# A graph attention layer: softmax divided after the turn, node marks made ahead, and smaller variance groups at the end

## The edit

The softmax no longer divides in the layout with one span per partition. TensorE turns the unnormalised weights and the denominators, and VectorE takes the reciprocal of the turned denominators (128 partitions, 16 to 32 elements, instead of 16 to 32 partitions, 128 elements) and multiplies by it where it had only copied. One multiplication per batch falls away and one turn per batch is added. The marks of groups 1 to 3 are made ahead of the loop, with two buffers for the one-hot matrices and with the banks of A for their counts. From tile 368 on the variance groups are of four tiles instead of eight (tiles 384 to 390 keep their groups).

```diff
-CALM = (2, 3, 4, 5, 6, 7, 8, 9, 10, 11, 11, 12, 15, 16)
-BRISK = (1, 2, 2, 3, 3, 4, 5, 6, 6, 7, 7, 8, 11, 12)
+CALM = (2, 3, 4, 5, 6, 7, 8, 9, 10, 11, 14, 15, 16)
+BRISK = (1, 2, 2, 3, 3, 4, 5, 6, 6, 7, 10, 11, 12)
 PACE = [None] + [BRISK] * 5 + [CALM] * (NB - 6)
 DONE = [-1] + [first_use(START[k]) - LEAD_M - PACE[k][-1] for k in range(1, NB)]
...
-VGROUPS = [(t, VAR) for t in range(0, 336, VAR)] + [(t, VAR // 2) for t in range(336, 384, VAR // 2)]
-VGROUPS += [(384, 4), (388, NT - 388)]
+VGROUPS = [(t, VAR) for t in range(0, 336, VAR)] + [(t, VAR // 2) for t in range(336, 368, VAR // 2)]
+VGROUPS += [(t, 4) for t in range(368, 388, 4)] + [(388, NT - 388)]
...
+        def counts(m):
+            bank = A[m % 2] if m < EARLY_MARKS else pC
+            return bank[0:MR_ROWS, 0:LOW]
+
...
             def count_edges(m):
 
                 pe.wait_ge(s_hot, 2 * (m + 1))
+                if m >= EARLY_MARKS:
+                    pe.wait_ge(s_has, m)
+                elif m >= 2:
+                    pe.wait_ge(s_edges_of, m - 1)
+                for i in range(MS):
+                    mm = pe.matmul(counts(m), hot_high[:, m % 2, i, :, :], hot_low[:, m % 2, i, :],
+                                   start=(i == 0),
+                                   stop=(i == MS - 1), skip_group_check=True)
+                mm.then_inc(s_count, 1)
+
+            def spread_counts(m):
+
+                pe.wait_ge(s_edges_of, m + 1)
                 if m:
                     pe.wait_ge(s_has, m)
-                for i in range(MS):
-                    mm = pe.matmul(counts, hot_high[:, i, :, :], hot_low[:, i, :], start=(i == 0),
-                                   stop=(i == MS - 1), skip_group_check=True)
-                mm.then_inc(s_count, 1)
-
-            def spread_counts(m):
-
-                pe.wait_ge(s_edges_of, m + 1)
                 pe.matmul(has, edges_of[0:MR_ROWS, :, :], own_tile[0:MR_ROWS, :], start=True, stop=True,
                           skip_group_check=True).then_inc(s_spread, 1)
 
...
-            def turn_alphas(k):
-                pe.wait_ge(s_alpha, k + 1)
+            def turn_back(k):
                 n = BATCHES[k]
-                pe.transpose(pS[:, P:P + n], alpha[0:n, :], ident[0:n, 0:n]).then_inc(s_alphaT, 1)
+                pe.wait_ge(s_exp, k + 1)
+                pe.wait_ge(s_denom, k + 1)
+                pe.transpose(turned_weights(k), w[0:n, :], ident[0:n, 0:n])
+                pe.transpose(turned_denoms(k), denom[0:n, :], ident[0:n, 0:n]).then_inc(s_turned_back, 1)
...
                 mark_banks()
+                turn_scores(0)
                 count_edges(0)
-                spread_counts(0)
-                turn_scores(0)
-                turn_alphas(0)
+                for m in range(EARLY_MARKS):
+                    if m + 1 < EARLY_MARKS:
+                        count_edges(m + 1)
+                    spread_counts(m)
+                turn_back(0)
                 for g in range(need(0) + 1):
                     aggregate(g)
                 for t in range(NT):
                     m, slot = t // MT + 1, t % MT
-                    if slot == COUNT_SLOT and m < NM:
+                    if slot == COUNT_SLOT and EARLY_MARKS <= m < NM:
                         count_edges(m)
-                    if slot == SPREAD_SLOT and m < NM:
+                    if slot == SPREAD_SLOT and EARLY_MARKS <= m < NM:
                         spread_counts(m)
...
                     if part == "recip":
-                        dve.wait_ge(s_soft, done + 7)
-                        dve.reciprocal(rdenom[rows, :], denom[rows, :]).then_inc(s_soft, 1)
-                    if part == "alpha":
-                        dve.wait_ge(s_soft, done + 8)
-                        dve.tensor_tensor(alpha[rows, :], w[rows, :], rdenom[rows, :], ALU.mult)\
-                            .then_inc(s_alpha, 1)
+                        dve.wait_ge(s_turned_back, k + 1)
+                        dve.reciprocal(rdenom[:, 0:BATCHES[k]], turned_denoms(k)).then_inc(s_recip, 1)
 
             def columns(k):
 
-                dve.wait_ge(s_alphaT, k + 1)
-                dve.tensor_copy(alpha_col[:, START[k]:START[k + 1]], pS[:, P:P + BATCHES[k]])\
-                    .then_inc(s_ready, 1)
+                dve.wait_ge(s_recip, k + 1)
+                dve.tensor_tensor(alpha_col[:, START[k]:START[k + 1]], turned_weights(k),
+                                  rdenom[:, 0:BATCHES[k]], ALU.mult).then_inc(s_ready, 1)
...
                 hot(0)
-                place_edges(0)
-                mark_nodes(0)
+                for m in range(EARLY_MARKS):
+                    if m + 1 < EARLY_MARKS:
+                        hot(m + 1)
+                    place_edges(m)
+                    mark_nodes(m)
                 scores(range(SCORED_BEFORE, SCORED_BEFORE + 4))
                 softmax(0, "z", "leaky", "runmax", "segmax", "shifted")
                 scores([SCORED_BEFORE + 4])
-                softmax(0, "runsum", "segsum", "denom", "recip", "alpha")
+                softmax(0, "runsum", "segsum", "denom")
                 scores([SCORED_BEFORE + 5])
+                softmax(0, "recip")
                 columns(0)
...
```

More of the change, by code:

```diff
@@ L101 @@
 NM = (NT + MT - 1) // MT
+EARLY_MARKS = 4
 HOT_SLOT, COUNT_SLOT, EDGES_SLOT, SPREAD_SLOT, HAS_SLOT = 1, 3, 6, 8, 10
@@ L128, in first_use @@
     return next(t for t in range(-1, NT) if need(t + 1) >= g)
-CALM = (2, 3, 4, 5, 6, 7, 8, 9, 10, 11, 11, 12, 15, 16)
-BRISK = (1, 2, 2, 3, 3, 4, 5, 6, 6, 7, 7, 8, 11, 12)
+CALM = (2, 3, 4, 5, 6, 7, 8, 9, 10, 11, 14, 15, 16)
+BRISK = (1, 2, 2, 3, 3, 4, 5, 6, 6, 7, 10, 11, 12)
 PACE = [None] + [BRISK] * 5 + [CALM] * (NB - 6)
 DONE = [-1] + [first_use(START[k]) - LEAD_M - PACE[k][-1] for k in range(1, NB)]
-(TURN, Z, LEAKY, RUNMAX, SEGMAX, SHIFT, EXPO, RUNSUM, SEGSUM, DENOM, RECIP, ALPHA, BACK, COLUMNS) = (
-    [None] + [DONE[k] + PACE[k][i] for k in range(1, NB)] for i in range(14))
+(TURN, Z, LEAKY, RUNMAX, SEGMAX, SHIFT, EXPO, RUNSUM, SEGSUM, DENOM, BACK, RECIP, COLUMNS) = (
+    [None] + [DONE[k] + PACE[k][i] for k in range(1, NB)] for i in range(13))
 PENALTY_AT = [None] + [max(0, Z[k] - 3) for k in range(1, NB)]
@@ L333, in gnn_kernel @@
         denom = sb("denom", [BMAX, P])
-        rdenom = sb("rdenom", [BMAX, P])
-        alpha = sb("alpha", [BMAX, P])
+        rdenom = sb("rdenom", [P, BMAX])
         alpha_col = sb("alpha_col", [P, NS])
@@ L340, in gnn_kernel @@
         M = sb("M", [P, MR, SPAN])
-        hot_high = sb("hot_high", [P, MS, MS, HS], BF16)
-        hot_low = sb("hot_low", [P, MS, LOW], BF16)
+        hot_high = sb("hot_high", [P, 2, MS, MS, HS], BF16)
+        hot_low = sb("hot_low", [P, 2, MS, LOW], BF16)
         edges_of = sb("edges_of", [P, HT, LOW], BF16)
@@ L408, in gnn_kernel @@
         pC = ps("pC", [P, 512])
-        counts, has = pC[0:MR_ROWS, 0:LOW], pC[:, MS * LOW:MS * LOW + MT]
+        has = pC[:, MS * LOW:MS * LOW + MT]
+        def counts(m):
+            bank = A[m % 2] if m < EARLY_MARKS else pC
+            return bank[0:MR_ROWS, 0:LOW]
         def rows_of_spans(k):
@@ L416, in gnn_kernel, with turned_weights, turned_denoms @@
         pe_terms = R[1][:, 0:NECH * 2]
+        def turned_weights(k):
+            return pS[:, P:P + BATCHES[k]]
+        def turned_denoms(k):
+            return pS[:, 2 * P:2 * P + BATCHES[k]]
         def projected(j):
@@ L482, in gnn_kernel @@
         s_exp = sem("s_exp")
-        s_alpha = sem("s_alpha")
-        s_alphaT = sem("s_alphaT")
+        s_denom = sem("s_denom")
+        s_turned_back = sem("s_turned_back")
+        s_recip = sem("s_recip")
         s_ready = sem("s_ready")
@@ L729, in _ @@
                                base=0, pattern=[[-1, P]], channel_multiplier=1).then_inc(s_const, 1)
-            pool.memset(hot_high[:, :, :, :], 0.0).then_inc(s_own, 1)
+            pool.memset(hot_high[:, :, :, :, :], 0.0).then_inc(s_own, 1)
             pool.memset(own_tile[:, :], 1.0).then_inc(s_own, 1)
@@ L1043, in count_edges @@
                 pe.wait_ge(s_hot, 2 * (m + 1))
-                if m:
+                if m >= EARLY_MARKS:
                     pe.wait_ge(s_has, m)
+                elif m >= 2:
+                    pe.wait_ge(s_edges_of, m - 1)
                 for i in range(MS):
-                    mm = pe.matmul(counts, hot_high[:, i, :, :], hot_low[:, i, :], start=(i == 0),
+                    mm = pe.matmul(counts(m), hot_high[:, m % 2, i, :, :], hot_low[:, m % 2, i, :],
+                                   start=(i == 0),
                                    stop=(i == MS - 1), skip_group_check=True)
@@ L1053, in spread_counts @@
                 pe.wait_ge(s_edges_of, m + 1)
+                if m:
+                    pe.wait_ge(s_has, m)
                 pe.matmul(has, edges_of[0:MR_ROWS, :, :], own_tile[0:MR_ROWS, :], start=True, stop=True,
@@ L1118, in _ @@
                     if t in BACK:
-                        turn_alphas(BACK.index(t))
```

(34 more changed lines are left out.)

## The computation

```
h = x @ Wn.T + bn
e = edge_attr @ We.T + be
a = leaky_relu(sum((h[src] + e) * attn), 0.01)      # one score per edge
a = exp(a - segment_max(a, dst)[dst])
a = a / (segment_sum(a, dst)[dst] + 1e-16)
out = relu(segment_sum(h[src] * a, dst))
x = layernorm(x + out)                              # over the features, eps 1e-5
```

## Baseline

| what | value |
| --- | --- |
| median of 3 executions (lowest, highest) | 642.72 us (641.0, 642.86) |
| profiled execution: its own time, its span | 643.01 us, 641.3 us |
| busy share of the span: TensorE, VectorE, ScalarE, GpSimd | 92%, 92%, 78%, 68% |
| chain that ended last: TensorE, VectorE, GpSimd, "issue" | 58%, 15%, 11%, 8% |
| gathers L761: count, busy, mean of one | 313, 330.5 us, 1056 ns |
| GpSimd busy from 150 to 190 us, instructions | 32.57 us, 28 |
| TensorE busy from 400 to 500 us | 100.00 us |
| first mark on VectorE in the setup | 61.99 to 64.75 us |
| chain from 188 to 263 us, from 263 us on: most of its pieces | VectorE, TensorE L1092 |
| one turn of 24 rows of scores on TensorE (at 117.70 us) | 0.28 us |

### Profiler output for the unedited kernel

The page is one execution under the profiler, slowest core; times in us unless marked ns, Lnnn a source line. Parts: engine busy times, 40 slices in busy tenths (PEclk is TensorE's granted clock), DMA queues, the critical chain, the costliest instruction groups (busy, mean ns, idle before and its releaser), DMA issues.

```text
span 641.3 us, 12918 instructions
## 1 busy us (share of the span) xinstructions
PE 593.1 (92%) x3406; PEld 534.1 (83%) x3406; DVE 587.0 (92%) x2492; ACT 499.7 (78%) x1143; POOL 438.6 (68%) x402
## 2 busy tenths in 40 slices
PE   5889299899999999999999999999999999999990
PEld 4777298789889888899899989989999999999990
DVE  6997689999999999999999999999999999889872
ACT  5722155689799788899899989999989999998762
POOL 5677777887887778778788878867877731125432
PEclk9999999999999999999999999999999999999996
DMA  8999462268778678787778788778877876669633
GB/s 267 326 353 224 123 211 57 80 196 251 240 235 255 214 238 243 223 249 250 233 247 243 243 251 246 238 243 252 243 231 235 248 226 194 190 188 317 212 126 127
DMA packets 127952, 143.73 MB, mean 224 GB/s; under 512 B 13958, under 2 KB 116492, under 8 KB 127878
## 3 DMA queue, kind: packets, MB, share of 16 engines
q1 hardware_dynamic: 111558, 116.34, 57.9%
q0 software_dynamic: 15488, 26.19, 14.7%
q10 hardware_dynamic: 832, 0.35, 0.2%
HBM read 106.57 MB, written 51.63 MB: 247 GB/s over the span
## 4 chain that ended last, share of the span: by engine, by line
PE 58%; DVE 15%; POOL 11%; issue 8%; DMA 3%; ACT 1%; ACTq 0%; POOLq 0%; DVEq 0%
PE R L1092 35%; PE A L1082 17%; POOL G L761 8%; DVE X L1472 4%; DVE junk L1187 3%; DVE stats L1478 3%; DVE M L1436 2%; PE R L998 2%; POOL rstd L786 2%; PE pC L1047 2%; DMA cont_dram<-X 1%; DMA c_lin<-c_out 1%; DMA dsw<-in_src,win_i 1%; PE pC L991 1%; PE A L991 0%
## 5 line engine op out<-in xcount | busy, mean ns | idle before, releaser
L1092 PE MATMUL R<-WT,AT 128*128 128x256 f32 x1564 | 401.8, 384 | 6.2 <-ACT AT L913 5.5
L761 POOL DMA_INDIRECT G<-in_x,srcidx x313 | 330.5, 1056 | 94.9 <-issue 78.9
L1092 PEld LDWEIGHTS R<-WT,AT 128*128 128x128 f32 x1564 | 275.8, 191 | 35.0 <-ACT AT L913 8.2
L1082 PE MATMUL A<-M,G 128*128 128x160 f32 x1252 | 222.8, 301 | 0.7 <-DVE M L1436 0.7
L1082 PEld LDWEIGHTS A<-M,G 128*128 128x128 f32 x1252 | 205.3, 191 | 17.0 <-DVE M L1436 0.8
L922 ACT ACTIVATE R<-bn_all,has_col 128x256 f32<-128x256 f32 x391 | 187.0, 479 | 35.8 <-DVE X L1472 34.6
L928 ACT ACTIVATE X<-X,nmr,rstd 128x256 f32<-128x256 f32 x358 | 210.1, 588 | 5.0 <-DVE nmr L1513 5.0
L1472 DVE SCALAR_TENSOR_TENSOR X<-R,X 128x256 f32<-128x256 f32 x391 | 159.9, 409 | 18.5 <-PE R L1092 17.2
L913 ACT COPY AT<-A 128x320 f32<-128x320 f32 x313 | 131.2, 419 | 45.8 <-PE A L1082 34.1
L1478 DVE BATCH_NORM_STATS2 stats<-X 128x6 f32<-128x256 f32 x391 | 160.3, 410 | 0.0
L786 POOL TENSOR_TENSOR rstd<-var_e,power 128x16 f32<-128x16 f32 (+3 forms) x29 | 76.1, 2624 | 82.3 <-DVE var_e L1507 82.0
(11 more groups left out here) (155 smaller groups left out, 258.9 us busy)
## 6 DMA issues: line engine op xcount, KB each, us to landing
X<-in_x SPq DMA_DIRECT2D x97, 512.0 KB, 5.3
out<-X SPq DMA_DIRECT2D x97, 512.0 KB, 3.8
X<-in_edge_attr SPq DMA_DIRECT2D x21, 320.0 KB, 7.0
ea_own<-in_edge_attr SPq DMA_DIRECT2D x18, 320.0 KB, 5.9
G<-in_x,srcidx POOLq DMA_INDIRECT x313, 3.9
X<-in_L_gnn_Wn SPq DMA_DIRECT2D x1, 256.0 KB
X<-in_x SPq DMA_DIRECT2D x1, 256.0 KB
out<-X SPq DMA_DIRECT2D x1, 256.0 KB, 3.9
```

Source lines behind the costliest of these rows:

```text
L761: pool.indirect_dma_start(G[:, g % RG, :], None, x, bass.IndirectOffsetOnAxis(ap=srcidx[:, g:g + 1], axis=0), bounds_check=N - 1, oob_is_e ...
L1082: mm = pe.matmul(A[g % 2][:, c * SPAN:(c + 1) * SPAN], G[:, g % RG, c * P:(c + 1) * P], M[:, g % MR, :], start=True, stop=True)
L1092: mm = pe.matmul(projected(t), AT[:, c, at:at + P], WT[:, c, :], start=False, stop=(c == KC - 1), skip_group_check=True)
```

## On the chip

The changed kernel took 639.97 us (median of 15 executions, 638.91 to 641.5) where the kernel before took 641.42 us beside it (640.96 to 643.32). The profiled execution of after lies at its median (640.0 us, span 638.3 us); that of before took 643.01 us (span 641.3 us), 1.6 us above its median, so of the 3.0 us between the two spans only about half belongs to the change.

What follows compares the result with a forecast made beforehand. It took GpSimd to bound the kernel up to the power ending at 164.71 us, VectorE (GpSimd almost full) from 165 to 263 us, then TensorE. Sum: -0.8 + 0.6 - 1.2 = -1.4 us, so 641.3 us, range 639.0 to 643.2.

Steps and rivals of the forecast that it cites:

- The marks ahead of the loop: Setup: three marks at 1.5 to 1.9 us each just fill VectorE's 5.37 us wait; saving in tiles 3 to 45 counted 0.
- the end: Last power, begun 0.85 us after its input: groups of four bring GpSimd's scaling and that input earlier, minus 1.2 us.
- the gain of the division: Softmax batches: 0 before the power wait ending at 164.71 us, minus 0.8 us until 263 us, plus 0.6 us after.
- Three softmax batches between 165 and 263 us: VectorE leads, saving about 0.9 us per batch, but GpSimd is almost full: perhaps 0.8 us together instead of 2.7.
- The six batches after 263 us: TensorE leads; the second turn costs it 0.1 us, at most 0.28 us, in each batch: plus 0.6 us.
- GpSimd's list: GpSimd's gathers and powers, unbroken from the setup on; 150 to 190 us: 28 instructions busy 32.57 us, 28 gaps of 0.30 us.

## Afterwards

### Why the time came out as predicted, and which steps of the prediction failed

The kernel became 1.7 us faster (ratio 0.9974), from three parts of which one works against the others. The main cause is the division after the turn: alone it made the kernel 1.3 us faster (ratio 0.9979, 0.9971 to 0.9988). The groups of four tiles at the end gave 0.9 us in the traces: from VectorE's last addition to the last offset it is 4.38 us in both kernels that have them, and 5.28 or 5.29 us in the five traced kernels without them and in the kernel before. The marks ahead of the loop with their doubled buffers cost about 1.0 us: alone they made the kernel 1.0 us slower (ratio 1.0016, 1.0007 to 1.0026), and the change without them was 2.7 us faster than before (ratio 0.9958, 0.9944 to 0.9972). Why they cost it is open.

The predicted 641.3 us, 1.4 us below the 642.72 us then known, hit the total, and in part by luck: a cost of 1.0 us was missed, and the gain of the division was put 1.1 us too low (0.2 us net instead of 1.3 us); the end was put 0.3 us too high. In what follows, the lead is how much earlier VectorE's addition for a tile starts than in the trace of before; the power is GpSimd's instruction that gives the inverse deviation of a group of tiles, and the offset is VectorE's instruction that waits for it.

- **The marks ahead of the loop were counted as 0.** This step failed. Two parts of its reasoning held. The three marks, 1.9 us each, just filled VectorE's wait of 5.37 us in the setup, as forecast: the first softmax began 0.27 us later than before. And the lead that they give the loop does end in a wait for GpSimd's first power: it is 4.12 us at tile 20 and 0.47 us at tile 24, and that wait grew from 1.22 to 4.92 us while VectorE passed it only 0.39 us earlier. What was missed is a cost of 1.0 us. The doubled one-hot buffers, with the marks left in the loop, made the kernel 1.0 us slower too (ratio 1.0015, 1.0004 to 1.0026), so the cost comes with the buffers and with the changes of order and banks around them, and the marks need not be early for it. The doubled buffer is cleared by GpSimd in 2.49 us instead of 1.29 us, which holds up VectorE's first conversion, and with it the first fetch of the edge windows, by 1.20 us; the prediction had not priced that. But this delay is not shown to be the cause: in the trace of the kernel with the doubled buffers alone the loop begins 1.83 us later, and by tile 40 only 0.15 us of it is left, as VectorE waits less for the first powers.
- **Three softmax batches between 165 and 263 us were to give 0.8 us together, instead of 2.7 us.** The mechanism was right and the size was not. Each reciprocal of 0.94 us that is done away with puts the loop 0.84 to 0.98 us ahead at its tile from tile 60 on. With the division alone, the first of the three (tile 60) lost its gain to the wait at the fourth offset: the lead was 2.20 us at tile 71 and 0.93 us at tile 72. The chain before is VectorE's from 188 us on, and the other two (tiles 90 and 120) kept theirs: the lead grew from 0.94 us at tile 80 to 3.36 us at tile 124 (264 us). That is 2.4 us, not 0.8 us. Two traced kernels with the old division gained nothing over the same tiles (from 0.75 to 0.42 us and from 0.48 to 0.47 us).
- **The six batches after 263 us were to cost 0.6 us, a second turn on TensorE each.** The size came out near, but not in the way that was given. With the division alone the lead fell from 3.36 us at tile 124 to 2.61 us at tile 390, by 0.75 us. The first loss came at a wait for GpSimd: at the ninth offset the wait for the power was 2.48 us instead of 1.21 us, and the lead fell from 3.24 us at tile 136 to 1.96 us at tile 152. The batch at tile 160 then still gave 1.1 us (3.22 us at tile 164). After that TensorE takes back what each batch gives; it is busy for all of the time from 360 to 600 us. A turn of the denominators took 0.21 to 0.26 us on TensorE, nearer to the upper bound of 0.28 us than to the 0.1 us that was counted; what the turns alone cost no run separates.
- **The end was to gain 1.2 us.** The mechanism was right: the last power began 0.08 us after its input was there, not 0.85 us, since GpSimd no longer scales three tiles first. That is 0.77 us. The input itself came only 0.13 us earlier after the last addition (3.42 us instead of 3.55 us), because VectorE still waits 0.72 us for the power of the group before. Together 0.9 us, not 1.2 us.

The sum of the measured parts is -1.3 - 0.9 + 1.0 = -1.2 us, within the interval of the measured -1.7 us.

GpSimd's list was said to run from 150 to 190 us with 28 gaps of 0.30 us; its idle time there is 7.4 us, in fewer gaps, as none stands ahead of a power, and the list is as full as was argued. That this list sets the time up to the fourth offset was tested by putting five gathers later in it: the first offset then came 2.8 us earlier with no wait. Yet that kernel became 1.7 us slower (ratio 1.0027, 1.0017 to 1.0038), with new waits of 0.68 and 1.19 us at offsets where there had been none. So the wait is real, but taking it away at one place does not shorten the run; where the 1.7 us went is open. With the early marks added to the late gathers the kernel was 0.9 us slower than before (ratio 1.0014, 1.0004 to 1.0023), so beside late gathers no cost of the marks is shown.

### What to carry to other kernels

Follow a gain instruction by instruction in two traces, as the start of the same operation in every round of the loop: it shows at once where a lead arises and which engine takes it back, and here most leads of 0.97 us were gone a few tiles later. Look first how late each traced execution lies in its own spread: the trace of before was 1.6 us above its median, as much as the whole change. Work moved into an idle stretch of one engine can have a price in what is prepared for it: here the doubled buffers cost 1.0 us with the marks moved or not. And a delay that a trace shows at the start is no cause until it is followed to the end: the 1.83 us of that kernel were nearly gone at tile 40. A total that fits proves no step: here a cost of 1.0 us that was missed and a gain of about 1.1 us that was undervalued cancelled out.

### What the runs showed of the hardware

VectorE's conversion of 128x160 integers, which took 1.32 us beside a clearing on GpSimd that ended at 4.16 us, took 2.52 us when the clearing ended at 5.36 us: it began at 2.94 us in both cases and ended 0.1 us after the clearing. The clearing itself took 1.29 us for 1440 elements of a partition and 2.49 us for 2880, so it was not slowed, and the conversion's end fits a wait for the clearing's end rather than a sharing of time. The Trainium skill says in "SBUF — State Buffer", section "SBUF: two separate sides", that VectorE, in a mode that uses two ports, and GpSimd share one pair of ports under an exclusive lock that is held for a whole instruction. The trace agrees with its 1.20 us; in which mode the conversion ran no run here shows.

A reciprocal's time went with the elements of a partition and not with the partitions: 0.94 us for 128 elements in 16, 24 or 32 partitions, and 0.24 to 0.26, 0.29 and 0.34 us for 16, 24 and 32 elements in 128 partitions (these read from PSUM).
